# A state-space stage whose work at the turn from one batch to the next is put in another order

## The edit

The padded input of the convolution (xpad) is no longer a buffer of its own: it shares one with dt of the same batch (padded), with the tokens of dt behind three columns of padding. The state has four slots instead of three. TensorE leaves the sum of the last state (n = 15) out of its phase and does it in the next phase, behind the first two spreading matmuls and ahead of the transposes. VectorE runs the first scan of the new batch ahead of the gating product y, which now waits for that sum. ScalarE copies B for step 2 before all else, takes the first two blocks of the projection, makes the decay of step 2, and then takes the other two blocks.

```diff
@@ -710,7 +710,6 @@
         expert_rows = [sb(f"expert_rows{k}", [P, TT, D], F32) for k in range(2)]
         xn, out = expert_rows[0], sb("out", [P, TT, D], F32)
         x_t = sb("x_t", [P, DC, S], F32)
-        xpad = sb("xpad", [P, IC, KC - 1 + S], F32)
         bc_res = out[0:96, 0:2, :].rearrange("p q d -> p (q d)")
         bc_mid = sb("bc_mid", [96, S], BF16)
 
@@ -719,13 +718,16 @@
                  "scale_r": sb(f"scale_r{k}", [P, TT], F32), "shift_r": sb(f"shift_r{k}", [P, TT], F32),
                  "xb": sb(f"xb{k}", [P, IC, S], F32),
                  "zs": sb(f"zs{k}", [P, IC, S], F32),
-                 "dt": sb(f"dt{k}", [P, IC, S], F32),
+                 "padded": sb(f"padded{k}", [P, IC, KC - 1 + S], F32),
                  "dtx": sb(f"dtx{k}", [P, IC, S], F32),
                  "bc": sb(f"bc{k}", [96, S], BF16)} for k in range(2)]
-        TP = 320
+        for row in rows:
+
+            row["dt"] = row["padded"][:, :, KC - 1:]
+        TP, NSLOT = 320, 4
         b_bc = sb("b_bc", [P, 2, TP], F32)
         decay, drive = sb("decay", [P, 2, IC, S], F32), sb("drive", [P, 2, IC, S], F32)
-        state = sb("state", [P, 3, IC, S], F32)
+        state = sb("state", [P, NSLOT, IC, S], F32)
 
         ya, bb, cb, pp = pb("ya", [P, IC, S]), pb("bb", [P, S]), pb("cb", [P, S]), pb("pp", [P, 2, S])
         ya_banks, pp_banks = [ya[:, i, :] for i in range(IC)], [pp[:, i, :] for i in range(2)]
@@ -750,7 +752,8 @@
             @block.gpsimd
             def _(pool):
                 nc.gpsimd.memset(neghalf[:, :], -0.5).then_inc(setup["pool_filled"], 1)
-                nc.gpsimd.memset(xpad[:, :, 0:KC - 1], 0.0).then_inc(setup["pool_filled"], 1)
+                for row in rows:
+                    nc.gpsimd.memset(row["padded"][:, :, 0:KC - 1], 0.0).then_inc(setup["pool_filled"], 1)
 
                 nc.gpsimd.memset(decay[:, :, :, 0:1], 0.0).then_inc(setup["pool_filled"], 1)
 
@@ -852,9 +855,11 @@
                         for c in range(DC):
                             act.wait_ge(t["tr_done"], c + 1)
                             nc.scalar.copy(x_t[:, c, :], pp_banks[c]).then_inc(t["xt_ready"], 1)
-                        for i in range(IC):
+
+                    def take_projected(first):
+                        for i in (first, first + 1):
                             act.wait_ge(t["in_done"], i + 1)
-                            nc.scalar.activation(xpad[:, i, KC - 1:], pp_banks[i % 2], ACT.Identity,
+                            nc.scalar.activation(other["padded"][:, i, KC - 1:], pp_banks[i % 2], ACT.Identity,
                                                  bias=b_in[:, i:i + 1]).then_inc(t["in_used"], 1)
 
                     def prologue_step(m):
@@ -924,16 +929,21 @@
                         nc.scalar.copy(b_in[:, :], pp[:, 0, 0:2 * IC]).then_inc(t["bias_copied"], 1)
                         for c in range(DC):
                             nc.scalar.activation(w_in[:, c, :], w_in[:, c, :], ACT.Copy, scale=ln_g[:, c:c + 1])
+                    if core:
+                        copy_b(2)
                     if prologue:
                         begin()
+                        take_projected(0)
                     for m in range(2, NS + 2):
                         if m < end and (core or m >= NS):
                             make_decay(m)
+                        if prologue and m == 2:
+                            take_projected(2)
                         if prologue:
                             prologue_step(m)
                         if ahead and m == 9:
                             normalise()
-                        if m < end and (core or m >= NS):
+                        if 2 < m < end and (core or m >= NS):
                             copy_b(m)
 
                 @block.vector
@@ -945,15 +955,16 @@
                             dve.wait_ge(t["decay_ready"], n - 1)
                             dve.wait_ge(t["part_ready"], n - 1)
                             dve.wait_ge(t["drive_ready"], n - 1)
-                        if n >= 3:
-                            dve.wait_ge(t["sum_done"], n - 2)
-                        nc.vector.tensor_tensor_scan(flat(state[:, n % 3, :, :]), flat(decay[:, n % 2, :, :]),
+                        if n >= NSLOT - epilogue:
+
+                            dve.wait_ge(t["sum_done"], n - NSLOT + 1 + epilogue)
+                        nc.vector.tensor_tensor_scan(flat(state[:, n % NSLOT, :, :]), flat(decay[:, n % 2, :, :]),
                                                      flat(drive[:, n % 2, :, :]), 0.0, ALU.mult, ALU.add).then_inc(t["scan_done"], 1)
 
                     def read_out(n):
                         dve.wait_ge(t["scan_done"], n + 1)
                         dve.wait_ge(t["c_done"], n + 1)
-                        nc.vector.tensor_tensor(state[:, n % 3, :, :], state[:, n % 3, :, :], over_blocks(cb[:, :]),
+                        nc.vector.tensor_tensor(state[:, n % NSLOT, :, :], state[:, n % NSLOT, :, :], over_blocks(cb[:, :]),
                                                 ALU.mult).then_inc(t["read_ready"], 1)
 
                     def drive_part(m):
@@ -1011,9 +1022,9 @@
                         if n == 12:
                             dt, dtx = other["dt"], other["dtx"]
                             dve.wait_ge(t["ln_ready"], 1)
-                            nc.vector.tensor_tensor(flat(dt[:, :, :]), flat(dt[:, :, :]), flat(dtx[:, :, :]), ALU.add).then_inc(t["dt_ready"], 1)
+                            nc.vector.tensor_tensor(dt, dt, dtx[:, :, :], ALU.add).then_inc(t["dt_ready"], 1)
                             dve.wait_ge(t["dt_ready"], 1)
-                            nc.vector.tensor_tensor(flat(dtx[:, :, :]), flat(dt[:, :, :]), flat(other["xb"][:, :, :]),
+                            nc.vector.tensor_tensor(dtx[:, :, :], dt, other["xb"][:, :, :],
                                                     ALU.mult).then_inc(t["dtx_ready"], 1)
 
                     def epilogue_step(n):
@@ -1023,11 +1034,12 @@
                             nc.vector.tensor_tensor(out[:, 2 * i:2 * i + 2, :], pp_banks[1 - i].rearrange("p (a d) -> p a d", a=2),
                                                     other["residual"][:, 2 * i:2 * i + 2, :], ALU.add).then_inc(t["out_ready"], 1)
 
+                    if core:
+                        scan(0)
                     if epilogue:
+                        dve.wait_ge(t["sum_done"], 1)
                         nc.vector.tensor_tensor(flat(other["zs"][:, :, :]), flat(ya[:, :, :]), flat(other["zs"][:, :, :]),
                                                 ALU.mult).then_inc(t["y_ready"], 1)
-                    if core:
-                        scan(0)
                     for n in range(NS):
                         if core:
                             if n + 1 < NS:
@@ -1081,7 +1093,7 @@
                             if n >= 2:
                                 pe.wait_ge(t["conv_used"], n - 1)
                             for k in range(KC):
-                                last = nc.tensor.matmul(pp_banks[n % 2], conv_diag[:, n * KC + k, :], xpad[:, n, k:k + S],
+                                last = nc.tensor.matmul(pp_banks[n % 2], conv_diag[:, n * KC + k, :], other["padded"][:, n, k:k + S],
                                                         start=(k == 0), stop=(k == KC - 1))
                             last.then_inc(t["conv_done"], 1)
                         if n == 5:
@@ -1131,12 +1143,18 @@
                                 last = nc.tensor.matmul(pp[:, 0, i:i + 1], w_in[:, c, i * P:(i + 1) * P], ln_b[:, c:c + 1],
                                                         start=(c == 0), stop=(c == DC - 1))
                         last.then_inc(t["fold_done"], 1)
-                    if prologue:
-                        pe_transpose_tokens(nc, pp_banks, xn, ident, t["tr_done"])
+                    def add_state(n, end_group):
+                        for i in range(IC):
+                            last = nc.tensor.matmul(ya_banks[i], ident[:, :], state[:, n % NSLOT, i, :], start=False, stop=end_group)
+                        last.then_inc(t["sum_done"], 1)
+
                     if core:
                         spread_c(0)
                         spread_b(2)
+                    if epilogue:
+                        add_state(NS - 1, True)
                     if prologue:
+                        pe_transpose_tokens(nc, pp_banks, xn, ident, t["tr_done"])
                         begin(0)
                         begin(1)
                     if core:
@@ -1159,9 +1177,8 @@
                         if core:
                             if n + 3 < end:
                                 spread_b(n + 3)
-                            for i in range(IC):
-                                last = nc.tensor.matmul(ya_banks[i], ident[:, :], state[:, n % 3, i, :], start=False, stop=(n == NS - 1))
-                            last.then_inc(t["sum_done"], 1)
```

(2 more changed lines are left out.)

## The computation

```python
xn = (x - mu) * rsqrt(var + LN_EPS) * ln_g + ln_b
x_b, z = split(xn @ w_in, 2)                 # 512 channels each
x_b = silu(causal_conv(x_b, conv_w, padding=3) + conv_b)   # 4 taps, one filter a channel
B_mat, C_mat = split(x_b @ w_xproj, 2)       # 16 states
dt = softplus(x_b @ w_dt + b_dt)
def step(h, ins):                            # over the 512 tokens
    h = exp(dt_t * A) * h + dt_t * B_t * x_t
    return h, (h * C_t).sum(states)
y = scan(step) + D * x_b
return (y * silu(z)) @ w_out + x
```

## Where the time went without the edit

| what | before |
|---|---|
| time, median of three runs | 3458.87 us |
| the profiled execution, its own time | 3461.95 us |
| span of the profiled execution | 3460.2 us |
| PE (TensorE matmuls) busy | 2753.6 us, 80% |
| DVE (VectorE) busy | 2132.8 us, 62% |
| ACT (ScalarE) busy | 1245.5 us, 36% |
| POOL (GpSimd) busy | 1150.2 us, 33% |
| scans, line 950 | 128, mean 4485 ns |
| read-out products by C, line 956 | 128, mean 2263 ns |
| state sums, line 1163 | 1024 matmul passes, mean 606 ns |
| first scan, last scan start | 1616.3 us, 2820.6 us |

### One profiled run, no edit

The page is one execution under the profiler, slowest core; times in us unless marked ns, Lnnn a source line. Parts: engine busy times, 40 slices in busy tenths (PEclk is TensorE's granted clock), DMA queues, the critical chain, the costliest instruction groups (busy, mean ns, idle before and its releaser), DMA issues. The chain is left out here.

```text
span 3460.2 us, 31583 instructions
## 1 busy us (share of the span) xinstructions
PE 2753.6 (80%) x9452; PEld 1412.4 (41%) x9452; DVE 2132.8 (62%) x2811; ACT 1245.5 (36%) x2088; POOL 1150.2 (33%) x666
## 2 busy tenths in 40 slices
PE   5687777877569999946878787878888665999993
PEld 3233333332265555522333333433334235655551
DVE  2666767767363223223989898898989976332334
ACT  1244444544312222215545454545455421122220
POOL 1110111110004555511434344343544640355551
PEclk7788888998858999968989999999999985899996
DMA  4312333213171111120000000000000008111115
GB/s 83 49 19 40 44 49 49 32 23 39 39 283 34 45 45 43 45 88 18 0 19 4 21 7 19 13 11 24 0 7 6 0 14 308 31 43 43 46 44 206
DMA packets 96465, 167.29 MB, mean 48 GB/s; under 512 B 14036, under 2 KB 68436, under 8 KB 94676
## 3 DMA queue, kind: packets, MB, share of 16 engines
q1 hardware_dynamic: 78456, 124.01, 14.4%
q0 software_dynamic: 13632, 37.24, 3.4%
q10 hardware_dynamic: 4224, 4.19, 0.3%
HBM read 100.40 MB, written 39.58 MB: 40 GB/s over the span
## 5 line engine op out<-in xcount | busy, mean ns | idle before, releaser
L832 POOL TENSOR_TENSOR mamba_drive<-mamba_dtx,mamba_b_bc 128x1280 f32<-128x1280 f32 x128 | 483.5, 3778 | 701.7 <-ACT mamba_b_bc L920 677.7
L950 DVE TENSOR_TENSOR_SCAN mamba_state<-mamba_decay,mamba_drive 128x2048 f32<-128x2048 f32 x128 | 573.4, 4485 | 49.1 <-POOL mamba_drive L832 41.4
L1558 PE MATMUL moe_h<-moe_w,moe_xs_t 128*128 x1136 | 538.6, 597 | 0.0
L1163 PE MATMUL mamba_ya<-mamba_state,mamba_ident 128*128 128x512 f32 x1024 | 472.2, 606 | 0.0
L435 DVE TENSOR_REDUCE att_negmax<-att_ring 128x1 f32<-128x512 f32 x512 | 333.5, 686 | 223.1 <-PE att_ring L562 214.1
L381 ACT ACTIVATE att_probs<-att_st 128x512 f32<-128x512 f32 x512 | 293.6, 598 | 364.7 <-PE att_st L587 360.6
L912 ACT ACTIVATE mamba_decay<-mamba_dt,mamba_a_neg 128x511 f32<-128x511 f32 x512 | 327.3, 712 | 170.1 <-DVE mamba_state L950 169.6
L956 DVE TENSOR_TENSOR mamba_state<-mamba_state,mamba_cb 128x2048 f32<-128x2048 f32 x128 | 289.6, 2263 | 10.0 <-PE mamba_cb L1063 10.0
L1163 PEld LDWEIGHTS mamba_ya<-mamba_state,mamba_ident 128*128 128x128 f32 x1024 | 200.1, 195 | 225.4 <-issue 219.2
L1488 POOL TENSOR_TENSOR moe_hid<-moe_up,moe_sil 128x512 f32<-128x512 f32 x142 | 179.0, 1260 | 331.7 <-issue 312.9
L587 PE MATMUL att_st<-att_q,att_k 98*128 98x512 bf16 x512 | 213.8, 422 | 93.8 <-DMA att_q<-att_nm_lo 70.0
(11 more groups left out here) (227 smaller groups left out, 3777.9 us busy)
## 6 DMA issues: line engine op xcount, KB each, us to landing
moe_w<-in_w SPq DMA_DIRECT2D x6, 4096.0 KB
att_q<-att_part SPq DMA_DIRECT2D x48, 256.0 KB, 7.8
att_k<-att_part SPq DMA_DIRECT2D x48, 256.0 KB, 9.4
moe_xn<-x_rows SPq DMA_DIRECT2D x8, 1024.0 KB, 7.8
normed_rows<-moe_xn SPq DMA_DIRECT2D x8, 1024.0 KB, 4.9
moe_b<-in_b SPq DMA_DIRECT2D x4, 2048.0 KB
mamba_expert_rows<-pair_rows SPq DMA_DIRECT2D x16, 512.0 KB, 5.6
moe_pair<-pair_rows SPq DMA_DIRECT2D x8, 1024.0 KB, 13.8
```

Source lines behind the costliest of these rows:

```text
L832: nc.gpsimd.tensor_tensor(drive[:, m % 2, :, 0:TP], source["dtx"][:, :, 0:TP], over_blocks(b_bc[:, m % 2, :], TP), ALU.mult).then_inc(t["d ...
L950: nc.vector.tensor_tensor_scan(flat(state[:, n % 3, :, :]), flat(decay[:, n % 2, :, :]), flat(drive[:, n % 2, :, :]), 0.0, ALU.mult, ALU.a ...
L1163: last = nc.tensor.matmul(ya_banks[i], ident[:, :], state[:, n % 3, i, :], start=False, stop=(n == NS - 1))
L1558: last = nc.tensor.matmul(out[:, i % 2, :], xs_t[:, i % 2, c, :], wgt[:, c, bass.ds(e * HID, HID)], start=(c == 0), stop=(c == DC - 1))
```

## Expected

VectorE was taken to set the pace, with TensorE the limit at each batch's head. Gains of 20 us for six batches, 6 for the first and 1 for the last sum to 27 us: 3432 us, range 3416 to 3448.

## On the chip

The edit saved 1.1% of the run time.

The changed kernel took 3423.08 us (median of four runs, 3410.37 to 3427.71), against 3459.24 us for the kernel before (four runs, 3455.71 to 3464.1): the ratio is 0.9889, with a 95% interval of 0.9859 to 0.9918, so 36 us less. On a second occasion the same two kernels took 3413.57 and 3457.51 us, ratio 0.9874 (0.9853 to 0.9895), 44 us less.

The account below looks back on a forecast made before the run.

Parts of the forecast that it names:

- the idle time of the stage at the turn of a batch: State-space stage: VectorE sets the pace and idles mostly at batch turns, 4.27 us before y, 7.26 before the first drive part.
- 13.5 us of idle time: VectorE's idle time per batch at the turn read: before y, the first drive part and the third scan.
- TensorE takes over as the limit: Head of a batch: the 3.6 us sum ahead of the transposes moves the projection's start from 2089.4 to near 2093.
- most of the gain at the third scan is lost by the fourth: Third scan from 2109.5 to 2101.5, but TensorE's work for step 3 leaves the fourth near 2113.9 instead of 2117.2.
- Decay 2 was expected 16.4 us after the start of the phase: Turn read: decay 2 ready near 2101.5, so the third scan starts there instead of at 2109.5.
- the fourth scan was expected at 28.8 us: Turn read: spreading of B near 2110, copy near 2110.8, drive at 2113.8, then the fourth scan near 2113.9.
- 3.3 us for each of six batches: Gain remaining at the fourth scan, taken for six batches: 20 us.
- VectorE sets the pace from there on: From the fourth scan VectorE is the limit again, and 3.3 us a batch remain.
- The sum of the last state moved to the next phase: Phase ends with the last drive, 1 us less; the sum puts 3.6 us ahead of TensorE's transposes in the next.
- First and last batch: First batch, no sum pending: perhaps 6 us gained; last batch, without projection: 1 us.
- The fourth slot and the shared buffer: Fourth state slot and padded buffer cost and bring nothing, as no scan waits for a sum.
- The strongest way to a slower kernel: TensorE a full sum behind each turn, limiting through four convolution steps: batches lose 2 us each, 3473 us; slower 0.05.

## Afterwards

### Why the prediction was right, and where it was short

The main cause of the outcome is ScalarE's new order at the start of a batch. With that alone (B for step 2 copied first, decay 2 made between the two halves of the projection) the kernel took 3417.05 us against 3457.51, as much gain as the full change (3423.08 and, repeated, 3413.57 us). With the early copy alone, and the decay left behind the projection, it took 3437.64 us against 3456.25, a little under half of the gain. Before, VectorE stood 4.2 to 7.3 us idle for that copy at each turn from the second batch to the seventh and 2.1 us more for GpSimd's drive behind it. After, the third scan starts with 0.2 us of wait, and the gating product y with 1.3 to 1.5 us. (The length of a batch below is the time from one y to the next.)

- **Where it acts.** The prediction put the idle time of the stage at the turn of a batch. That was right: the idle time ahead of the first drive part is gone. It took the turn that it read, that of the fourth batch, for the usual one, with 13.5 us of idle time. It was the worst of them. The five other turns with a sum pending and a projection had 4.2 to 4.4 us ahead of the drive part where this one had 7.26 us, some 10.5 us in all; over the 4.6 batches from 1900 to 2600 us that is about 48 of the 77 us for which VectorE idled ahead of its scans, drive parts and gating products. Two things made this turn longer. One is the start of the projection, 3.32 us behind the start of the phase and not 1.79 as in the third batch. ScalarE's copies of the transposed input, which it waits for, came 2.19 us behind the start of the phase there and 0.67 us in the other:

```profile
1933.29 1.07 ACT L854 COPY mamba_x_t<-mamba_pp 128x512 f32<-128x512 f32 x2 [5.82 <-PE mamba_pp L113]
```

```profile
2088.28 1.07 ACT L854 COPY mamba_x_t<-mamba_pp 128x512 f32<-128x512 f32 x2 [7.45 <-PE mamba_pp L113]
```

  It is the one turn at which the loop over pairs of batches goes round; that this is the reason was not tested. The other is the clock (stretch, length, then busy time of PE, PEld, DVE, ACT and POOL, granted clock, DMA share, GB/s):

```profile
1932.00:1940.00 8.00, 7.08 (x23) 3.60 (x24) 7.37 (x3) 2.45 (x4) 0.19 (x1) 1.00 0.62 199
...
2086.00:2094.00 8.00, 6.13 (x17) 3.11 (x18) 7.92 (x3) 1.76 (x3) 0.19 (x1) 0.79 0.64 197
```

  At 1932 the projection ran at a granted clock of 1.00 and its first two blocks took 3.70 us; at 2086 the clock was 0.79 over the same 8 us and they took 5.26 us. A clock of 1.00 is the level of 2.4 GHz; 0.79 is a mix of it with that of 1.2 GHz. The Trainium skill (TensorE: Matmul & The Clock Gate, "HAM oscillation — how this bites in real kernels") tells of a TensorE that idles between groups of matmuls and starts the next at the lower clock; here it had stood idle 1.2 to 1.5 us at the barrier in both turns, and it fell in one.

- **TensorE takes over as the limit, and most of the gain at the third scan is lost by the fourth.** Right in kind: the fourth scan still waits 2.2 us for a drive behind the convolution, and the drive part ahead of it 1.2 us. Decay 2 was expected 16.4 us after the start of the phase and came at 15.7; the fourth scan was expected at 28.8 us and came at 26.6. Two terms of this sum were off in opposite ways: the deferred sum took 5.1 to 5.3 us at each of these turns, with the granted clock at its lower level over part of it, where 3.6 were counted, and the projection behind it ran at the full clock, 3.70 us where 5.26 were counted.

- **3.3 us for each of six batches: the step that failed, by its size.** The prediction worked the 3.3 us out as the gain at the fourth scan of the fourth batch, held that VectorE sets the pace from there on, so that nothing more changes, and took it for all six batches. Two full batches and the one without loading did gain 3.3 or 3.4 us (153.5, 153.2 and 150.1 us became 150.2, 149.8 and 146.8), but that this is the same figure is luck. Counted from the last scan of the batch before, the third batch had gained 2.5 us at its fourth scan, and 3.5 at its fifth. In the fourth batch, the one that was read, the fourth scan came 5.3 us earlier and the batch ended 9.6 us shorter. The three long batches (2, 4 and 5) gained 8.2, 9.6 and 8.0 us. So the six gave 35.8 us where 20 were counted, and with them the stage's 41.5 us against 27. What was missing:

  Ahead of the fifth scan VectorE makes four products that weight the loaded rows. Before, they stood behind GpSimd's drive, and after, the drive had ended by then; the first two rows are of the kernel before, the last two of the kernel after:

```profile
1966.21 2.91 POOL L832 TENSOR_TENSOR mamba_drive<-mamba_dtx,mamba_b_bc 128x1280 f32<-128x1280 f32 x1 [6.08 <-ACT mamba_b_bc L920]
...
1967.95 2.64 DVE L975 SCALAR_TENSOR_TENSOR mamba_x_in<-mamba_expert_rows,mamba_now_weight,mamba_x_in 128x256 f32<-128x256 f32 x4
```

```profile
1940.83 2.94 POOL L835 TENSOR_TENSOR mamba_drive<-mamba_dtx,mamba_b_bc 128x1280 f32<-128x1280 f32 x1 [4.40 <-ACT mamba_b_bc L925]
...
1944.02 1.66 DVE L986 SCALAR_TENSOR_TENSOR mamba_x_in<-mamba_expert_rows,mamba_now_weight,mamba_x_in 128x256 f32<-128x256 f32 x4
```

  These groups took 2.6 to 3.2 us in batches 1 to 6 of before and 1.7 after, 7.3 us in all. ScalarE's new order alone brings this gain (the products of the stage take 23.0 us there, 30.2 before and 22.9 after), and the early copy alone does not (30.9).

  Next, two of the three long batches held a scan of 7.1 us, held up by a GpSimd drive that had started 0.8 us ahead of it. With that drive made to wait in the kernel before, all long scans went and the time fell from 3456.25 to 3448.18 us. In the changed kernel only the first batch has such a scan, so 5.4 us of its gain (2 x 2.7) is of this kind.

  Last, the eleventh scan waited 1.8 to 2.2 us for GpSimd's drive in the long batches of before and 0.2 to 0.4 us in the short ones and in those of after. It came 1.5, 3.0 and 1.5 us later behind the tenth, 6 us in all. In these batches the granted clock fell to its lower level some 83 to 85 us behind y, on the matmuls of dt that hold up the spreading of B for this step: they took 4.86 to 6.43 us instead of 3.60. In the changed kernel the level is lower 53 us behind y, and then from 107 us on, in each of batches 2 to 6. The run with the held drive bears this out, as there the lower clock fell 64 and not 85 us behind y in the fourth batch, and that batch took 156.3 us instead of 159.4. So does a run in which another drive was held, which left the scans of 7.1 us as they were and gained nothing in time (3456.94 us): 64 us there too, and 156.5 us. Why the lower clock falls at one place and not at another stays open.

- **The sum of the last state moved to the next phase.** Expected: 1 us won at the tail, 3.6 us of TensorE's time lost at the head. The tail gave 1.0 to 1.1 us and the sum took 5.1 to 5.3 us, and it is no source of gain. With ScalarE's old order it makes the kernel slower, 3490.62 us against 3457.51, since it delays the projection and the copy of B behind it. With the new order it costs 3.1 us in the stage (1177.8 against 1174.7), too little to be seen in the times (3417.05 against 3413.57 and 3423.08). That is what is left of a larger loss. Up to the tenth scan the full change is 1.1 to 3.4 us behind the new order alone in each of batches 2 to 7, 12.6 us together. Some 9 us come back, as the new order alone has the eleventh scan 9.2 to 9.5 us behind the tenth in four batches, with the matmuls of dt at the lower clock, and a scan of 7.1 us in the fifth, and the full change has neither.

- **First and last batch.** 6 us were expected of the first and 6.8 us came (158.1 to 151.3, from the first scan of the stage to the first VectorE instruction of the next phase). The last was expected to give 1 us and took 1.1 us more up to y: at its head the gating product of the batch before waits 1.3 us for the sum, and there is no projection whose wait the change could shorten. The output projection that follows took 7.17 instead of 9.94 us, at the full clock.

- **The fourth slot and the shared buffer.** Taken as worth nothing, and no run speaks against it: no scan waits for a sum in either trace, and ScalarE's order without either took 3417.05 us. They were not tried alone.

- **The total.** 3432 us was forecast and 3423.08 us measured, 27 us of gain against 36. The strongest way to a slower kernel, TensorE a full sum behind at each turn, is what the deferred sum does without ScalarE's new order (3490.62 us), where it cost more than the 2 us a batch that were put on it; in the full change it did not come to pass.

### What to carry to other kernels

When several engines meet in a barrier, look at what each does first behind it: a copy of 0.4 us that stands behind the whole projection can hold up the engine that sets the pace. Moved alone it gave a little under half of the gain here, as the next in line, decay 2, then held up the same scan. A change of several parts can be one part with gain and one with harm that the first hides, so run them apart. Before one turn's sum is multiplied by the number of turns, list how long each turn took; two kinds of batch in the trace mean that a second mechanism is at work. Look at the busy time too: an instruction that another engine holds up counts as busy, as some 12 us of the gain did here.

### What the runs showed of the hardware

A scan of 2048 columns and a GpSimd product held each other up by order of start: a drive 0.8 us ahead made the scan take 7.10 us instead of 4.42, a scan 0.21 us ahead made the drive take 6.92 us instead of 2.9. Four weighting products of VectorE took 2.64 us behind a drive and 1.66 us clear of it. Making one drive a batch wait for the scan cost the next scan 0.1 us and bought 8 us. The stage repeats to 0.1 us between two traces of one program, lower clock and all, while the whole kernel's times spread by 8 to 17 us. The same matmuls can meet either level of the clock: eight of the projection took 5.26 or 3.70 us, eight of dt 6.43, 4.86 or 3.60 us. The last output projection took 9.94 us before, at a granted clock of 0.72 over the stretch around it, and 7.17 us after, at 1.00. TensorE had stood idle 3.27 us ahead of it before, behind the barrier, and 2.38 us after, behind the deferred sum:

```profile
2836.00:2848.00 12.00, 9.94 (x32) 7.97 (x32) 2.66 (x3) 0.00 (x0) 0.00 (x0) 0.72 0.01 1
```

```profile
2787.00:2797.00 10.00, 7.17 (x32) 6.00 (x32) 3.17 (x3) 0.00 (x0) 0.00 (x0) 1.00 0.01 2
```
